# Group-wise broadcast of the second modulation rows, later loads of three experts, and new order lists in a one-core AdaLN block kernel

## What was changed

SyncE loads the weights of experts 0 to 4 where it loaded all eight. The second modulation rows are no longer one transfer ahead of the sorted rows, but one transfer for each group behind the sorted rows of that group, each with a semaphore of its own. The weights of experts 5 to 7 are loaded behind the first of these. The step lists of all four compute engines are reordered as well; the work in them and the number of spare matmuls (74) are the same.

```diff
@@ SyncE
-            for e in range(E):
+            def load_expert(e):
                 sp.dma_start(w1_s[:, e, :], moe_w1[:, e, :]).then_inc(ld_w1[e], 16)
                 sp.dma_start(w2_s[:, e, :, :], moe_w2[:, e, :, :]).then_inc(ld_w2[e], 16)
+
+            for e in range(E_FRONT):            # E_FRONT = 5
+                load_expert(e)
                 if e == 1:
...
             sp.wait_ge(mod_ready, 1)
             sp.dma_start(mod_dram[:, GA * D:], mod_s[:, GA * D:]).then_inc(mod_stored[1], 16)
             sp.wait_ge(mod_stored[1], 16)
-            sp.dma_start(mod_r[:, :, GA:, :].rearrange("p b m d -> p b (m d)"),
-                         mod_dram[:, GA * D:].unsqueeze(0).broadcast_to([P, B, (NMOD - GA) * D])
-                         ).then_inc(mod_rows[1], 16)
             for g in range(NG):
                 load_sorted(g)
+                b0, nb = GROUPS[g]
+                sp.dma_start(mod_r[:, b0:b0 + nb, GA:, :].rearrange("p b m d -> p b (m d)"),
+                             mod_dram[b0:b0 + nb, GA * D:].unsqueeze(0).broadcast_to([P, nb, (NMOD - GA) * D])
+                             ).then_inc(mod_rows_of[g], 16)
+                if g == 0:
+                    for e in range(E_FRONT, E):
+                        load_expert(e)
@@ VectorE, step fin (GpSimd's step fm likewise)
-                        dve.wait_ge(mod_rows[1], 16)
+                        dve.wait_ge(mod_rows_of[g], 16)
@@ PE_ORDER, its first lines
-modh.0.1 modh.0.0 mod.0.0-1 spare.3.0 hT.0.0 spare.2.1 wT.0.0 hr.0.0 spare.4.2 srow.0.0 wM.0.0 spare.1.3 scol.0.0
-spare.15.4 place.0.0 spare.5.5 hT.1.0 spare.2.6 perm.0.0 hr.1.0 spare.4.7 srow.1.0 spare.4.8 scol.1.0 spare.2.9 n1.0.0
-spare.4.10 inproj.0.3 spare.2.11 inproj.0.0-2 place.1.0 spare.1.12 hT.2.0-1 mix.0.0 attn.0.0 spare.2.13 hr.2.0
-spare.10.14 n2.0.0 srow.2.0 spare.2.15 logits.0.0 spare.1.16 up.0.0-1 scol.2.0 up.0.2 down.0.0-1 n1.1.0 up.0.3
+modh.0.1 modh.0.0 mod.0.0 spare.1.0 mod.0.1 spare.1.1 wT.0.0 hT.0.0 spare.1.2 hr.0.0 spare.4.3 srow.0.0 spare.1.4
+wM.0.0 scol.0.0 spare.15.5 place.0.0 spare.5.6 hT.1.0 spare.2.7 perm.0.0 hr.1.0 spare.4.8 srow.1.0 spare.1.9 scol.1.0
+spare.2.10 n1.0.0 spare.4.11 inproj.0.3 inproj.0.0-2 spare.2.12 place.1.0 spare.3.13 mix.0.0 spare.1.14 hT.2.0
+attn.0.0 hT.2.1 spare.7.15 hr.2.0 spare.7.16 n2.0.0 srow.2.0 spare.3.17 logits.0.0 up.0.0 scol.2.0 up.0.1-2 down.0.0-1
+n1.1.0 gateT.0.0 up.0.3 inproj.1.0-1 inproj.1.3 inproj.1.2 bias2.0.0 up.0.4-5 mix.1.0 down.0.2-3 soft.0.0 attn.1.0
...
```

More of the change, by code:

```diff
@@ L67 @@
 PE_ORDER = """
-modh.0.1 modh.0.0 mod.0.0-1 spare.3.0 hT.0.0 spare.2.1 wT.0.0 hr.0.0 spare.4.2 srow.0.0 wM.0.0 spare.1.3 scol.0.0
-spare.15.4 place.0.0 spare.5.5 hT.1.0 spare.2.6 perm.0.0 hr.1.0 spare.4.7 srow.1.0 spare.4.8 scol.1.0 spare.2.9 n1.0.0
-spare.4.10 inproj.0.3 spare.2.11 inproj.0.0-2 place.1.0 spare.1.12 hT.2.0-1 mix.0.0 attn.0.0 spare.2.13 hr.2.0
-spare.10.14 n2.0.0 srow.2.0 spare.2.15 logits.0.0 spare.1.16 up.0.0-1 scol.2.0 up.0.2 down.0.0-1 n1.1.0 up.0.3
-gateT.0.0 inproj.1.0-1 inproj.1.3 inproj.1.2 up.0.4 bias2.0.0 mix.1.0 up.0.5 soft.0.0 down.0.2 attn.1.0 down.0.3
@@ L73 @@
[L73 to L82, removed]
@@ L83 @@
-down.4.7 spare.1.17 gu.6.0 dn.4.0 hqT.4.1 spare.2.18 dn.4.1 h2T.7.0 hqT.5.0 gu.7.0 dn.5.0 spare.2.19 hqT.6.0
-spare.3.20 dn.6.0 hqT.7.0 spare.2.21 dn.7.0
+modh.0.1 modh.0.0 mod.0.0 spare.1.0 mod.0.1 spare.1.1 wT.0.0 hT.0.0 spare.1.2 hr.0.0 spare.4.3 srow.0.0 spare.1.4
+wM.0.0 scol.0.0 spare.15.5 place.0.0 spare.5.6 hT.1.0 spare.2.7 perm.0.0 hr.1.0 spare.4.8 srow.1.0 spare.1.9 scol.1.0
+spare.2.10 n1.0.0 spare.4.11 inproj.0.3 inproj.0.0-2 spare.2.12 place.1.0 spare.3.13 mix.0.0 spare.1.14 hT.2.0
@@ new lines @@
+attn.0.0 hT.2.1 spare.7.15 hr.2.0 spare.7.16 n2.0.0 srow.2.0 spare.3.17 logits.0.0 up.0.0 scol.2.0 up.0.1-2 down.0.0-1
+n1.1.0 gateT.0.0 up.0.3 inproj.1.0-1 inproj.1.3 inproj.1.2 bias2.0.0 up.0.4-5 mix.1.0 down.0.2-3 soft.0.0 attn.1.0
+place.2.0 up.0.6-7 down.0.4-5 up.0.8-9 down.0.6-7 wqT.0.0 up.0.10-11 down.0.8-9 n2.1.0 up.0.12-13 down.0.10-11
+up.0.14-15 logits.1.0 down.0.12-13 up.1.0-1 down.0.14-15 up.1.2-3 gateT.1.0 down.1.0 soft.1.0 up.1.4 bias2.1.0
+down.1.1 n1.2.0 up.1.5-6 down.1.2-3 inproj.2.0 inproj.2.2 h2T.0.0 inproj.2.1 inproj.2.3 down.1.4 mix.2.0 up.1.7
@@ new lines @@
+down.1.5 wqT.0.1 attn.2.0 up.1.8-9 down.1.6 up.1.10 down.1.7 gu.0.0 down.1.8-9 up.1.11 n2.2.0 gu.0.1 up.1.12 h2T.1.0
+up.1.13 logits.2.0 down.1.10-11 gu.1.0 up.1.14-15 h2T.2.0 down.1.12 up.2.0 down.1.13 gu.1.1 gateT.2.0 down.1.14-15
+soft.2.0 up.2.1-2 bias2.2.0 up.2.3 wqT.0.2 down.2.0 up.2.4 down.2.1 up.2.5 gu.2.0 down.2.2-3 up.2.6-7 down.2.4-5
+up.2.8-9 down.2.6-7 up.2.10-11 down.2.8-9 up.2.12 gu.2.1 down.2.10 up.2.13 h2T.3.0 down.2.11 hqT.0.0 up.2.14-15
+down.2.12-13 gu.3.0 up.3.0 down.2.14-15 up.3.1-2 down.3.0 gu.3.1 down.3.1 up.3.3-4 h2T.4.0 down.3.2 up.3.5 down.3.3
@@ L85 @@
+up.3.6 down.3.4 gu.4.0-1 down.3.5 up.3.7 up.4.0 down.3.6 dn.0.0 down.3.7 up.4.1 down.4.0 hqT.1.0 gu.4.2-3 up.4.2
+h2T.5.0 down.4.1 up.4.3 hqT.2.0 dn.1.0 gu.5.0-1 down.4.2 dn.2.0 hqT.3.0 up.4.4 down.4.3 dn.3.0 up.4.5 down.4.4 up.4.6
+down.4.5 up.4.7 down.4.6 hqT.4.0 h2T.6.0 down.4.7 gu.6.0 dn.4.0 hqT.4.1 spare.5.18 dn.4.1 spare.1.19 h2T.7.0 hqT.5.0
+gu.7.0 dn.5.0 spare.2.20 hqT.6.0 dn.6.0 hqT.7.0 spare.2.21 dn.7.0
 """
 DVE_ORDER = """
-silu.0.0 lnA.0.0-2 lnA.1.0-2 mod.0.0 lnB.0.0 lnC.0.0 lnA.2.0-1 wbc.0.0 lnA.2.2 scol.0.0 eq.0.0 lnB.1.0 rank.0.0-1
@@ L89 @@
[L89 to L112, removed]
+silu.0.0 lnA.0.0-2 mod.0.0 lnB.0.0 lnC.0.0 wbc.0.0 lnA.2.0-2 lnA.1.0-2 wM.0.0 scol.0.0 eq.0.0 lnB.1.0 rank.0.0-1
@@ new lines @@
+lnC.1.0 pl.0.0 pos.0.0 pl.0.1 lnB.2.0 pos.0.1-2 n1A.0.0 pos.0.3 n1A.0.1-2 lnC.2.0 n1B.0.0 lnB.2.1 scol.1.0 eq.1.0
+lnC.2.1 rank.1.0 yA.0.0 rank.1.1 pos.1.0-3 yA.0.1 yB.0.0-1 rank.0.2 mix.0.0-1 smA.0.0-1 attn.0.0 n2A.0.0-2 smB.0.0-2
+ix.0.0 n2B.0.0 wmx.0.0-1 wsc.0.0 wrc.0.0 wq.0.0 lgA.0.0-2 lgB.0.0-5 wsc.0.1 n1A.1.0-2 smB.0.3-4 lgB.0.6-7 smB.0.5
+n1B.1.0 smA.1.0 scol.2.0 smA.1.1 fin.0.0-1 smA.2.0 eq.2.0 yA.1.0 rank.1.2 finA.0.0 bias2.0.0 acc.0.0 finA.0.1 yA.1.1
+yB.1.0-1 eq.2.1 smA.2.1 rank.2.0 smD.0.0 finA.0.2 fin.0.2 mix.1.0-1 rank.2.1 pos.2.0 smD.0.1 pos.2.1-2 rank.2.2
@@ new lines @@
+wrc.0.1 attn.1.0 pos.2.3 n2A.1.0-2 wra.0.0 wqb.0.0 acc.0.2 wq.0.1 smB.1.0 fn.0.0 fmx.0.0 wmx.0.2 fsc.0.0 frc.0.0
+n2B.1.0 fq.0.0 acc.0.4 wra.0.1 wqb.0.1 smB.1.1 fra.0.0 fin.2.0-1 finA.2.0 lgA.1.0-2 fqb.0.0 smD.0.2 lgB.1.0-1 acc.0.6
+lgB.1.2-5 n1A.2.0-1 smB.1.2 n1A.2.2 smB.1.3-4 lgB.1.6-7 smB.1.5 wsc.0.2 n1B.2.0 fin.1.0 finA.2.1 fin.1.1 finA.1.0
+finA.2.2 smD.1.0-1 smB.2.0 bias2.1.0 finA.1.1 acc.1.0 finA.1.2 wrc.0.2 smB.2.1-2 wq.0.2 fin.1.2 fn.1.0 smD.1.2 fin.2.2
+fn.2.0 smB.2.3 fmx.1.0 fmx.2.0 fsc.1.0 frc.1.0 yA.2.0 fq.1.0 fra.1.0 yB.2.0 yA.2.1 fqb.1.0 smB.2.4 mix.2.0 ix.1.0
@@ new lines @@
+yB.2.1 wra.0.2 wqb.0.2 mix.2.1 fsc.2.0 acc.1.2 attn.2.0 frc.2.0 n2A.2.0-2 n2B.2.0 fq.2.0 hg.0.0 fin.4.0-1 finA.4.0
+hh.0.0 acc.1.4 finA.4.1 hg.0.1 hh.0.1 fra.2.0 fqb.2.0 lgA.2.0-1 hmx.0.0 lgA.2.2 hsc.0.0 hrc.0.0 lgB.2.0-5 hq.0.0
+finA.4.2 fin.4.2 smB.2.5 lgB.2.6 hg.1.0 hra.0.0 acc.1.6 lgB.2.7 hh.1.0 hqb.0.0 fin.3.0-1 finA.3.0 hg.1.1 finA.3.1
+hh.1.1 finA.3.2 fin.3.2 fn.3.0 fmx.3.0 fsc.3.0 bias2.2.0 frc.3.0 fq.3.0 smD.2.0 acc.2.0 hmx.1.0 hsc.1.0 smD.2.1
+hrc.1.0 hq.1.0 fn.4.0 hra.1.0 hg.2.0 fra.3.0 hqb.1.0 fqb.3.0 acc.2.2 acc.2.4 hh.2.0 hg.2.1 hh.2.1 fmx.4.0 smD.2.2
@@ new lines @@
+fsc.4.0 frc.4.0 hmx.2.0 hsc.2.0 hrc.2.0 fq.4.0 acc.2.6 hq.2.0 fra.4.0 hg.3.0 hra.2.0 fqb.4.0 fin.5.0-1 finA.5.0
+acc.3.0 finA.5.1-2 fin.5.2 hh.3.0 hg.3.1 hh.3.1 acc.3.1 fn.5.0 fmx.5.0 hmx.3.0 fsc.5.0 frc.5.0 acc.3.2 hqb.2.0 acc.3.3
+fq.5.0 hsc.3.0 hrc.3.0 hq.3.0 acc.3.4 hra.3.0 fra.5.0 hg.4.0 hh.4.0 acc.3.5 hg.4.1 hh.4.1 hqb.3.0 fqb.5.0 acc.3.6
+hmx.4.0 hsc.4.0 hrc.4.0 acc.3.7 fin.6.0 hq.4.0 fin.6.1 yo.0.0 finA.6.0-1 acc.4.0 finA.6.2 hg.4.2 hh.4.2 fin.6.2 fn.6.0
+fmx.6.0 hra.4.0 hqb.4.0 hg.4.3 hh.4.3 acc.4.1 hmx.4.1 fsc.6.0 frc.6.0 fq.6.0 hsc.4.1 hrc.4.1 hq.4.1 yo.1.0 hh.5.0-1
@@ L113 @@
+acc.4.2 hra.4.1 yo.2.0 hmx.5.0 hqb.4.1 fra.6.0 fqb.6.0 acc.4.3 ix.2.0 fsb.6.0 yo.3.0 hsc.5.0 hrc.5.0 hq.5.0 acc.4.4
+hra.5.0 acc.4.5 hqb.5.0 acc.4.6-7 fin.7.0-1 finA.7.0-2 fin.7.2 hh.6.0 fn.7.0 yo.4.0 fmx.7.0 fsc.7.0 frc.7.0 fq.7.0
+hmx.6.0 fra.7.0 hsc.6.0 fqb.7.0 fsb.7.0 hrc.6.0 hq.6.0 yo.4.1 hra.6.0 hqb.6.0 hh.7.0 hmx.7.0 hsc.7.0 hrc.7.0 hq.7.0
+hsb.6.0 yo.5.0 hra.7.0 hqb.7.0 hsb.7.0 yo.6.0 yx.6.0 yo.7.0 yx.7.0
 """
@@ L116 @@
 silu.0.0 modh.0.1 modh.0.0 hT.0.0 wT.0.0 hr.0.0 mod.0.1 srow.0.0 sign.0.0 hT.1.0 perm.0.0 hr.1.0 srow.1.0 n1c.0.0
[L117 to L125, removed]
@@ L126 @@
-fqm.6.0 hqT.3.0 gelu.4.4-5 hqm.5.0 gelu.4.6-7 hqT.4.0 h2T.6.0 gact.6.0 hqT.4.1 fqm.7.0 h2T.7.0 hqm.6.0 gact.7.0
-hqT.5.0 hqm.7.0 hqT.6.0 hqT.7.0
+n1.0.0 sign.1.0 tanh.0.0 u.0.1 tanh.0.1 u.0.0 expc.0.0 hT.2.1 hT.2.0 hr.2.0 n2c.0.0 n2.0.0 srow.2.0 expl.0.0
+gelu.0.0-1 n1c.1.0 gelu.0.2 n1.1.0 wqm.0.0 gelu.0.3 gateT.0.0 tanh.1.0-1 u.1.1 u.1.0 sign.2.0 gelu.0.4-5 wg.0.1
```

(32 more changed lines are left out.)

## The computation

```python
mod = silu(c) @ wmod                      # 8 x 6 x 128: sa, ca, ga, sb, cb, gb
h = layernorm(x) * (1 + ca) + sa
# attn branch: half of the tokens of each sample is chosen by a router, then sorted
scores = relu(h @ modr_w1 + b1) @ modr_w2
idx = sort(top_k(scores, 128)); w = softmax(topk_scores)
tok = h[idx]
u, res = split(ln(tok) @ m_in_w); u = u * conv_w + conv_b
tok += (u * f(u) * silu(res)) @ m_out_w
gate = top2_softmax(ln(tok) @ moe_r_w)    # 8 experts, all computed, gated
tok += sum_e gate[e] * (gelu(ln(tok) @ w1[e] + b1[e]) @ w2[e] + b2[e])
x = x + ga * (h with h[idx] = tok * w)
# ffn branch, on all tokens
h = layernorm(x) * (1 + cb) + sb
x = x + gb * fp4_linear(silu(fp4_linear(h, w_gate)) * fp4_linear(h, w_up), w_down)
```

## Baseline

| | before |
|---|---|
| time, median of 3 runs (lowest to highest) | 225.19 us (224.93 to 226.35) |
| the profiled execution: its own time, its span | 226.26 us, 224.5 us |
| TensorE matmul busy | 206.7 us, 92% of the span |
| VectorE, ScalarE, GpSimd busy | 171.5, 142.1, 92.1 us |
| chain that ended last | TensorE 75%, VectorE 10%, DMA 5% |
| DMA over the whole span | 15.03 MB, mean 67 GB/s |

### One profiled run, no edit

The page is one execution under the profiler, slowest core; times in us unless marked ns, Lnnn a source line. Parts: engine busy times, 40 slices in busy tenths (PEclk is TensorE's granted clock), DMA queues, the critical chain, the costliest instruction groups (busy, mean ns, idle before and its releaser), DMA issues.

```text
span 224.5 us, 4470 instructions
## 1 busy us (share of the span) xinstructions
PE 206.7 (92%) x1379; PEld 169.8 (76%) x1379; DVE 171.5 (76%) x596; ACT 142.1 (63%) x376; POOL 92.1 (41%) x116
## 2 busy tenths in 40 slices
PE   1688998979999999999999999999999999999681
PEld 1144455668999996798998788999899888997451
DVE  4656997879785496984978878967477889977981
ACT  2145284859996988947686637666548667776420
POOL 7249376110579143034010260505133135886663
PEclk9969999999999999999999999999999999999998
DMA  5689949700046200000000000000000000010011
GB/s 156 196 256 344 377 140 382 202 26 0 1 140 151 88 3 0 1 3 0 1 3 0 0 0 3 0 1 4 0 0 23 3 0 3 25 39 12 23 35 35
DMA packets 11686, 15.03 MB, mean 67 GB/s; under 512 B 1440, under 2 KB 7560, under 8 KB 11664
## 3 DMA queue, kind: packets, MB, share of 16 engines
q1 hardware_dynamic: 10384, 11.60, 16.7%
q0 software_dynamic: 1280, 3.16, 4.0%
HBM read 11.58 MB, written 3.18 MB: 66 GB/s over the span
## 4 chain that ended last, share of the span: by engine, by line
PE 75%; DVE 10%; DMA 5%; issue 3%; ACT 2%; POOL 2%; SPq 1%; POOLq 1%; DVEq 0%; ACTq 0%
PE up_ps L1306 26%; PE down_ps L1306 25%; PE aux_ps L1306 19%; PE aux_ps L1309 5%; DMA hx<-x_dram 2%; DMA rows_dram<-hx,row_to 2%; DVE hx L942 1%; DMA sorted_s<-rows_dram 1%; DVE stats L867 1%; DVE hx L934 1%; POOL out_dram L649 1%; ACT hh L708 1%; DVE hq L954 1%; POOL rstd L577 1%; DVE qa L1259 1%
## 5 line engine op out<-in xcount | busy, mean ns | idle before, releaser
L798 ACT ACTIVATE h1T<-up_ps,par 128x256 f32<-128x256 f32 (+1 forms) x160 | 57.3, 434 | 21.8 <-PE up_ps L1306 18.3
L1306 PE MATMUL down_ps<-w_s,h1T 128*128 128x128 f32 x512 | 64.7, 276 | 0.0
L1306 PEld LDWEIGHTS down_ps<-w_s,h1T 128*128 128x128 f32 x512 | 62.1, 192 | 3.1 <-issue 1.0
L1306 PE MATMUL up_ps<-n2T,w_s 128*128 128x256 f32 (+1 forms) x320 | 63.9, 339 | 0.6 <-ACT h1T L798 0.6
L1306 PEld LDWEIGHTS up_ps<-n2T,w_s 128*128 128x128 f32 x320 | 50.2, 191 | 6.0 <-issue 1.5
L577 POOL TENSOR_TENSOR rstd<-veps,half_pow 128x2 f32<-128x2 f32 (+3 forms) x17 | 14.6, 861 | 50.5 <-DVE veps L876 50.4
L1259 DVE SCALAR_TENSOR_TENSOR qa<-qb,qa 128x704 f32<-128x704 f32 (+5 forms) x40 | 26.5, 682 | 4.4 <-ACT qb L662 3.9
L628 POOL TENSOR_TENSOR acc<-acc,weigh 128x256 f32<-128x256 f32 x12 | 10.0, 831 | 35.9 <-ACT weigh L747 35.8
L1161 DVE SCALAR_TENSOR_TENSOR acc<-down_ps,gate,acc 128x128 f32<-128x128 f32 x40 | 12.8, 345 | 11.3 <-PE down_ps L1306 8.3
L1306 PE MATMUL aux_ps<-w_guT,h2T 128*128 128x352 f32 x64 | 21.2, 459 | 0.0
L1306 PE MATMUL up_ps<-upper,ones_b 128*128 128x512 bf16 x74 | 20.1, 387 | 0.0
(11 more groups left out here) (198 smaller groups left out, 337.9 us busy)
## 6 DMA issues: line engine op xcount, KB each, us to landing
w_s<-moe_w_dram SPq DMA_DIRECT2D x16, 256.0 KB, 6.5
mod_r<-mod_dram SPq DMA_DIRECT2D x1, 2048.0 KB, 11.8
sorted_s<-rows_dram SPq DMA_DIRECT2D x14, 128.5 KB, 2.3
mod_r<-mod_dram SPq DMA_DIRECT2D x1, 768.0 KB, 4.5
hx<-x_dram SPq DMA_DIRECT2D x2, 256.0 KB, 3.9
hx<-x_dram SPq DMA_DIRECT2D x1, 512.0 KB, 6.1
wmod_s<-wmod_dram SPq DMA_DIRECT2D x1, 256.0 KB, 4.6
w_in_s<-w_in_dram SPq DMA_DIRECT2D x1, 256.0 KB, 5.2
```

Source lines behind the costliest of these rows:

```text
L798: last = A.activation(h1T[:, m % 2, hc, 0:n], up_ps[j % UP_BANKS][:, h * n:(h + 1) * n], ACT.Gelu, bias=col("moe_b1", e * HC + hc))
L1306: return nc.tensor.matmul(o, lhsT=l, rhs=r, start=start, stop=stop)
```

## A guess before measuring

The prediction took TensorE to bound the kernel from about 50 us on. It subtracted 0.5 us for the last scatter and 0.4 us at the front: 225.2 - 0.5 - 0.4 = 224.3 us, range 222.0 to 226.7 us.

## Measured

New time over old: 1.0171, so slower.

The changed kernel is slower: 229.94 us in the median of 4 runs (228.25 to 230.8) against 225.77 us (224.93 to 226.89), a ratio of 1.0171 with a 95% interval of 1.0136 to 1.0207 (an estimate from the runs, not the quotient of the two medians, which is 1.0185). The forecast was 224.3 us, within 222.0 to 226.7 us.

A forecast was written before the change was run, and what follows sets the result against it.

The forecast's parts named there:

- What bounds the kernel: From about 50 us on TensorE bounds the kernel; time can only be won or lost in the latency chain ahead.
- The collision: Last scatter of group 1: 1.8 us possible without the broadcast, mostly eaten by the new 2 MB, at most 0.5 us left.
- No new wait for the late weights and rows: Experts and modulation rows come well before their first use, so no new wait arises from them.
- The strongest way to the other side: New 2 MB hits group 1's last scatter and sorted rows harder; TensorE idles some 2 us more at `n1`: 226.5 us.
- The gain at the front: First transposes of `h`, in a low-clock stretch: with `wT` moved ahead TensorE idles less, 0.4 us gained on the chain.
- Step lists taken as neutral: TensorE's work and number of spare matmuls don't change; the reordered lists were counted only at the front, at 0.4 us.

## Afterwards

### Why the prediction was wrong

**The main cause.** The change puts 2 MB (512 KB of modulation rows and the 1.5 MB of experts 5 to 7) in flight at the moment when GpSimd sends out the last scatter of group 1. That scatter then took 6.69 us instead of 3.98, TensorE stood for 4.28 us at `n1` of group 1 (the step that transposes the rows loaded behind this scatter), and the kernel lost 1.7%. With the three experts loaded in front again and all else as changed, the scatter took 3.9 us and the kernel 225.22 us, 0.9998 of the kernel before. With them loaded later still, behind the rows of group 1, it took 225.18 us, 0.9986 of the kernel before. With the new transfers under the old step lists the loss was there, 231.44 us.

**What bounds the kernel: right.** I took TensorE to be the bound behind 50 us, so that whatever shifts its start there shifts the end. In the profiled executions the two kernels differ by 4.5 us of span, and it adds up: 1.85 us at the start of `n1` of group 1, 1.34 us between that and `place` of group 2 (10.51 against 9.17 us), 1.33 us behind it (167.6 against 166.3 us to the end).

**The collision: named, but priced like the one it replaced, and this is the step that failed.** I said that without the 2,048 KB broadcast the last scatter could win 1.8 us, and that the new 2 MB would eat most of it and leave up to 0.5 us. Nothing was left: the scatter took 2.71 us longer than before (6.69 us; with the same 2 MB around it 6.65 us where the modulation rows of group 1 were held back, 6.9 us with spare matmuls added and 7.12 us with the old step lists), and in the profiled execution the sorted load behind it 2.12 us longer. The error is in taking 2 MB for 2 MB. The broadcast of the kernel before was issued at 29.93 us and landed 11.8 us later, at 41.7 us, so the scatter of 39.27 us met only its last 2.5 us. The scatters ahead of it fared worse, as this line of the kernel before shows (DMA issues between 30 and 40 us, the last scatter among them):

```profile
rows_dram<-hx,row_to POOLq DMA_INDIRECT x7, 5.8
```

The new 2 MB was issued from 34.09 to 38.4 us, around a scatter of 36.30 us, which therefore met most of it: at the 370 GB/s that the DMA engines moved between 40 and 45 us, 2,048 KB is an estimated 5.7 us of transfer. The hoped-for 1.8 us was too large as well. It took the 2.2 us of a sorted load as the mark for a scatter, but the eight scatters of group 2 in the kernel before, with no transfer of weights or modulation rows beside them, took 2.9 us in the median, which leaves 1.1 us at most; and with the three experts in front or later still the last scatter of group 1 took 3.9 and 4.0 us. "DMA: Bandwidth & Descriptors" of the Trainium skill, section "Queues, rings and completion order", says that each DMA engine takes turns between the queue rows that have work for it, packet by packet. The traces agree that one queue slows another: the scatters run on GpSimd's queue and the weights on SyncE's, and the last scatter took 6.69 us with the weights beside it and 3.9 us without.

**The sorted load of 4.33 us: open.** The modulation rows of group 1 are issued 0.48 us behind the last sorted load of group 1, and I took them for a second collision. Held back until that load had landed, the load took 2.82 us and `n1` started 1.30 us earlier in the trace; the kernel's time, 228.97 us, can't be told from that of the changed kernel. But with the rows right behind it the load took 2.2 us with all experts in front, 2.2 us with the three experts later still, and 2.5 us with the transfers as changed and only spare matmuls added. What made it 4.33 us in the profiled execution isn't shown.

**No new wait for the late weights and rows: right.** I said that the experts and the modulation rows would come well before their first use. The trace of the changed kernel shows no engine waiting for either of them.

**The strongest way to the other side: right in kind, too small.** I named just this, the last scatter and sorted rows hit harder and TensorE idle at `n1` of group 1, at 2 us more of idleness and 226.5 us, and put it inside the range. (2 us more than the forecast of 224.3 us would be 226.3 us, and with only the gain at the front kept 226.8 us; the figure lies between.) The idleness ahead of `n1` was 4.28 us against 0.71 us, 3.57 us more. What I left out is what idleness does to TensorE's clock: it was granted at a mean of 0.57 between 50 and 54 us, and the same work took 10.51 us instead of 9.17. With 16 spare matmuls in the idle stretch the clock stayed at 1.00, the same work took 9.14 us, and the median was 228.69 us, some 1.2 us less, though the intervals of the two ratios overlap (1.005 to 1.017 and 1.0136 to 1.0207). "TensorE: Matmul & The Clock Gate" of the Trainium skill, section "HAM oscillation — how this bites in real kernels", describes this pattern, a wait for a DMA after which TensorE starts at the lower clock; this trace agrees (a wait of 4.28 us, then 0.57). Not every wait did it: with the modulation rows of group 1 held back TensorE stood for 3.30 us, and the clock stayed at 1.00.

**The gain at the front: right in kind, mis-sized.** I expected 0.4 us from the transposes moved into a stretch of low clock. The scatter of group 1 went out 2.97 us earlier. Some of that may not be the change's: the clock between 10 and 15 us was 0.66 in the profiled execution of the kernel before, and 1.00 with the new transfers under the old lists, where the scatter went out at 37.67 us. The five other kernels with the new lists sent it out between 36.55 and 36.92 us. So the lists brought some 0.8 to 1.4 us; that the other 1.6 us came from the low clock isn't shown.

**Step lists taken as neutral: wrong as a piece, nearly right in the sum.** I counted the lists only at the front. Under the old transfers they cost 3.6% (233.6 us), because they let VectorE wait for the sorted rows of group 0 ahead of the second norm of that group. Under transfers by group they win at the front and give 1.3 us back behind `place` of group 2: from there to the end it is 167.6 to 167.7 us in all six kernels with the new lists, whatever their transfers, and 166.3 us in both with the old ones. In the changed kernel TensorE waits for 3.93 us in that part, for 3.03 us in the kernel before; the remaining 0.4 us weren't traced. The win of 0.8 to 1.4 us and the 1.3 us given back fit the kernel without the collision ending level with the one before and not ahead of it.

### What to carry to other kernels

When a transfer is moved, don't compare sizes but look at what is still in flight at the moment when a scatter or load of the critical chain is issued: the same 1.5 MB cost 4.7 us in the medians (ratios to the kernel before of 1.0171 and 0.9998) around a scatter and nothing 7 us later. An idle stretch of TensorE is to be priced with the slow clock that may follow it, here 1.3 us on top of some 3.6 us. A single slow load in one trace (4.33 us here) is to be looked up in the traces of neighbouring kernels before it is explained: in three with the same order of transfers behind it, it took 2.2 to 2.5 us. Step orders and transfers that were made for each other can't be judged alone: here each half by itself had a higher median (233.6 and 231.4 us, ratios 1.036 and 1.026) than both together (229.9 us, 1.017), though for the transfers alone the intervals overlap.

### What the runs showed that I had not expected

- New step lists under old transfers lost 3.6%, through one small cast of VectorE that reads a loaded tile (4.77 us of waiting ahead of 0.17 us of work).
- With sixteen useless matmuls more the median was lower, 228.69 against 229.94 us (the intervals overlap), in line with the clock of 1.00 instead of 0.57 behind them.
- The scatters slowed by the old broadcast (5.8 us in the median) were in the trace of the kernel before; only the last one, which I read, was quick.
- Which stretch gets the low clock differs between runs of nearly the same start: 0.66 between 10 and 15 us in the profiled execution of the kernel before, 1.00 there in that of the new transfers with the old lists.
